# Sorting edges by node block: ranks counted per lane instead of per edge tile, four chunks to a unit

## What was changed

A unit becomes four chunks, so that there are 101. `rank` no longer sums over all edges ahead in the four tiles: it adds the lower triangular product of the four tiles, which for each lane (partition) counts the edges of each block in the lanes ahead, in one 196-column result per unit. What precedes an edge within its own lane is found by comparing block numbers of neighbouring tiles (`same_lane`) and added to all places after the pass. The three step columns are multiplied in one matmul per chunk and lie in four PSUM banks in place of two; the node products move to banks 2 and 3. The splitting of the attributes into second and third parts is cut into 101 pieces each, which ScalarE and GpSimd do during the ranking pass. The row part is made by ScalarE during the counting. `index_now` is filled for four chunks at once.

```diff
-UNIT = 2 * TILES
+UNIT = 4 * TILES
...
-    UNITS = CHUNKS // 2
+    UNITS = CHUNKS // 4
...
-            for n in range(2):
-                pool.wait_ge(s_part, n + 1)
-                g.tensor_tensor(attr_s, attr_s, pay[:, :, ATTR_AT + n:PARTS:3], ALU.subtract).then_inc(s_rest, 1)
...
+            def take_first(d):
+                cols = ds(d * UNIT, UNIT)
+                g.tensor_tensor(attr_s[:, cols, :], attr_s[:, cols, :], pay[:, cols, ATTR_AT:PARTS:3], ALU.subtract).then_inc(s_rest1, 1)
+            def take_second(d):
+                cols = ds(d * UNIT, UNIT)
+                pool.wait_ge(s_part2, d + 1)
+                g.tensor_tensor(attr_s[:, cols, :], attr_s[:, cols, :], pay[:, cols, ATTR_AT + 1:PARTS:3], ALU.subtract).then_inc(s_rest2, 1)
...
-                    pool.wait_ge(s_ranked, 2 * d - 2)
...
+                    pool.wait_ge(s_ranked, d - 1)
                 g.tensor_tensor(diag[r][0:EDGES], spread(ident_two[0:EDGES, :], 1, SLOTS4),
                                 spread(diag_of[0:EDGES, ds(d * SLOTS4, SLOTS4)], 2, NB), ALU.mult).then_inc(s_diag, 1)
...
+            with pool.Fori(2, UNITS // 2) as i:
                 for r in range(2):
                     spread_offsets(i * 2 + r, r)
-            if CHUNKS // SLOTS4 % 2:
-                spread_offsets(CHUNKS // SLOTS4 - 1, 0)
+                    take_first(i * 2 + r)
+                    take_second(i * 2 + r - 3)
...
+            act.wait_ge(s_rowlow, 1)
+            a.activation(pay[:, :, 0], row_i, ACT.Relu, bias=1.0).then_inc(s_rowpay, 1)
             act.wait_ge(s_attr, 32)
-            for n in range(3):
-                if n:
-                    act.wait_ge(s_rest, n)
-                a.activation(pay[:, :, ATTR_AT + n:PARTS:3], attr_s, ACT.Copy).then_inc(s_part, 1)
+            a.activation(pay[:, :, ATTR_AT:PARTS:3], attr_s, ACT.Copy).then_inc(s_part1, 1)
...
-                    act.wait_ge(s_index, c - 3)
+                    act.wait_ge(s_index, c - 7)
                 a.activation(from_run[r][0:EDGES, :], iota[0:EDGES, :], ACT.Sign, bias=edge_at[0:EDGES, ds(c, 1)]).then_inc(s_from, 1)
+            def second_parts(d):
+                cols = ds(d * UNIT, UNIT)
+                act.wait_ge(s_rest1, d + 1)
+                a.activation(pay[:, cols, ATTR_AT + 1:PARTS:3], attr_s[:, cols, :], ACT.Copy).then_inc(s_part2, 1)
+            def third_parts(d):
+                cols = ds(d * UNIT, UNIT)
+                act.wait_ge(s_rest2, d + 1)
+                a.activation(pay[:, cols, ATTR_AT + 2:PARTS:3], attr_s[:, cols, :], ACT.Copy).then_inc(s_part3, 1)
...
+            def unit(u, r, n, first=False, parts=2):
+                for h in range(SLOTS4):
+                    compare_runs(u * SLOTS4 + h, r % 2 * 4 + h, first and r < 2)
+                    if r % 2 == 0 and h == 1 and n is not None and not (first and r == 0):
+                        copy_rows(n - 1, first and r == 2)
+                if r % 2 == 0 and n is not None and not (isinstance(n, int) and n >= NB):
+                    copy_nodes(n, first and r == 0)
+                if parts > 0:
+                    second_parts(u - 1)
+                if parts > 1:
+                    third_parts(u - 5)
...
-                a.activation(index_now[k], run_index[:, ds(c, 1)], ACT.Copy)
+                if k == 0:
+                    a.activation(index_now[h], run_index[:, ds(c, SLOTS4)], ACT.Copy)
                 a.activation(sorted_pay[k], psum[:, k, 0:RUN * PARTS], ACT.Copy).then_inc(s_out, 1)
...
+            v.tensor_scalar(row_i, row_i, P - 1, None, ALU.bitwise_and).then_inc(s_rowlow, 1)
+            v.tensor_scalar(is_real, block_i[:, FULL:COLS], NB - 0.5, None, ALU.is_lt)
             with dve.Fori(1, COUNTS // 2) as i:
                 for h in range(2):
                     mark_counted(i, h)
...
-            v.tensor_scalar(row_i, row_i, P - 1, None, ALU.bitwise_and).then_inc(s_v, 1)
-            v.tensor_scalar(is_real, block_i, NB - 0.5, None, ALU.is_lt).then_inc(s_v, 1)
-            v.memset(pay[:, :, 1], 0.0)
...
-            v.scalar_tensor_tensor(out=pay[:, :, 0], in0=row_i, scalar=1.0, in1=is_real, op0=ALU.add, op1=ALU.mult).then_inc(s_rowpay, 1)
-            dve.wait_ge(s_dst, 32)
-            dve.wait_ge(s_rowpay, 1)
-            v.tensor_scalar(row_i, col_i, BITS, None, ALU.arith_shift_right).then_inc(s_colsplit, 1)
-            dve.wait_ge(s_colsplit, 1)
-            v.tensor_scalar(col_i, col_i, P - 1, None, ALU.bitwise_and).then_inc(s_colsplit, 1)
...
+            dve.wait_ge(s_dst, 32)
+            dve.wait_ge(s_rowpay, 1)
+            v.tensor_tensor(pay[:, FULL:COLS, 0], pay[:, FULL:COLS, 0], is_real, ALU.mult).then_inc(s_pays, 1)
+            v.tensor_scalar(row_i, col_i, BITS, None, ALU.arith_shift_right).then_inc(s_colsplit, 1)
+            dve.wait_ge(s_colsplit, 1)
+            v.tensor_scalar(col_i, col_i, P - 1, None, ALU.bitwise_and).then_inc(s_colsplit, 1)
...
+            v.memset(same_lane, 0.0).then_inc(s_same, 1)
+            dve.wait_ge(s_same, 1)
+            v.tensor_tensor(lane_count[:, :, 1:4], of_lane[:, :, 1:4], of_lane[:, :, 0:3], ALU.is_equal).then_inc(s_same, 1)
...
+            v.tensor_copy(steps[0:EDGES, :, 0], psum[0:EDGES, 4, 0:CHUNKS])
+            v.tensor_copy(steps[0:EDGES, :, 1], psum[0:EDGES, 6, 0:CHUNKS])
+            v.tensor_copy(steps[0:EDGES, :, 2], psum[0:EDGES, 5, 0:CHUNKS]).then_inc(s_tables, 1)
...
+            v.tensor_tensor(same_far, of_lane[:, :, 2:4], of_lane[:, :, 0:2], ALU.is_equal).then_inc(s_same, 1)
...
+            dve.wait_ge(s_same, 3)
+            v.tensor_tensor(lane_count[:, :, 2:4], lane_count[:, :, 2:4], same_far, ALU.add).then_inc(s_same, 1)
+            dve.wait_ge(s_same, 4)
+            v.tensor_tensor(same_far[:, :, 0], of_lane[:, :, 3], of_lane[:, :, 0], ALU.is_equal).then_inc(s_same, 1)
+            dve.wait_ge(s_same, 5)
+            v.tensor_tensor(lane_count[:, :, 3], lane_count[:, :, 3], same_far[:, :, 0], ALU.add).then_inc(s_pos, 1)
...
-                    dve.wait_ge(s_pos, u - 1)
-                v.tensor_tensor(picked[r % 2], psum[:, r, 0:NB * UNIT].rearrange("p (t k) -> p t k", k=NB), of_unit[r],
-                                ALU.mult).then_inc(s_picked, 1)
+                    dve.wait_ge(s_pos, u)
+                bank = psum[:, r % 2, 0:SLOTS4 * NB].rearrange("p (c k) -> p c k", k=NB)
+                v.tensor_tensor(picked[r % 2].rearrange("p (c t) k -> p c t k", t=TILES), spread(bank, 2, TILES),
+                                of_unit[r].rearrange("p (c t) k -> p c t k", t=TILES), ALU.mult).then_inc(s_picked, 1)
...
-            dve.wait_ge(s_pos, UNITS)
+            dve.wait_ge(s_pos, UNITS + 1)
+            v.tensor_tensor(pos_i, pos_i, same_lane, ALU.add).then_inc(s_pos, 1)
+            dve.wait_ge(s_colpay, 1)
+            dve.wait_ge(s_pos, UNITS + 2)
...
-            at_run = psum[:, 6:8, :].rearrange("p b c -> p (b c)")[:, 0:2 * CHUNKS].rearrange("p (c n) -> p c n", n=2)
-            v.tensor_tensor(run_index, at_run[:, :, 0], spare_of, ALU.add).then_inc(s_idx, 1)
+            at_run = psum[:, 4:8, :].rearrange("p b c -> p (b c)")[:, 0:4 * CHUNKS].rearrange("p (c n) -> p c n", n=4)
+            v.tensor_tensor(run_low, at_run[:, :, 2], spare_of, ALU.add).then_inc(s_idx, 1)
             v.tensor_scalar(carry_to, at_run[:, :, 1], -1.0, None, ALU.add).then_inc(s_idx, 1)
+            dve.wait_ge(s_idx, 1)
+            v.tensor_tensor(run_index, at_run[:, :, 0], run_low, ALU.add).then_inc(s_idx, 1)
...
-            dve.wait_ge(s_part, 3)
+            dve.wait_ge(s_part1, 1)
+            dve.wait_ge(s_part2, UNITS)
+            dve.wait_ge(s_part3, UNITS)
+            dve.wait_ge(s_pays, 2)
             dve.wait_ge(s_colpay, 1)
-            dve.wait_ge(s_idx, 2)
...
-            def rank(u, d, r, first=False):
-                bank = psum[:, r, 0:NB * UNIT].rearrange("p (c t k) -> p c t k", c=2, k=NB)
-                of = of_unit[r].rearrange("p (c t) k -> p c t k", c=2)
+            at_run = psum[:, 4:8, :].rearrange("p b c -> p (b c)")
+            def rank(u, r, first=False):
+                bank = psum[:, r % 2, 0:SLOTS4 * NB].rearrange("p (c k) -> p c k", k=NB)
+                of = of_unit[r].rearrange("p (c t) k -> p c t k", t=TILES)
                 pe.wait_ge(s_marked, u + 1)
-                if not first:
-                    pe.wait_ge(s_picked, u - 3)
-                t.matmul(bank, lower_b, of, start=True, stop=False, skip_group_check=True)
-                for n in range(TILES - 1):
-                    t.matmul(bank[:, :, n + 1:TILES, :], ones_b, spread(of[:, :, n, :], 2, TILES - 1 - n),
-                             start=False, stop=False, skip_group_check=True)
-                pe.wait_ge(s_diag, d + 1)
-                t.matmul(bank, ones_b[0:EDGES, :], spread(diag[r // 2][0:EDGES, r % 2 * 2:r % 2 * 2 + 2, :], 2, TILES),
-                         start=False, stop=True, skip_group_check=True).then_inc(s_ranked, 1)
```

(149 more changed lines are left out.)

41 lines of the change are left out of this document (19 added, 22 removed).

## The program it belongs to

```python
row, col = edge_index[0], edge_index[1]
r_vec, dist = edge_attr_tensor[:, :3], edge_attr_tensor[:, 3:4]
xj = node_features[col]
...                                   # m0, m1: products of xj, r_vec, dist and small weights
msg = jnp.concatenate([m0, m1.reshape(e, 96)], axis=-1)
agg = jax.ops.segment_sum(msg, row, num_segments=n)
...                                   # u0, u1: bilinear products of node_features and agg
return node_features + upd            # then layernorm(x + this)
```

## Baseline

| what | value |
| --- | --- |
| time, median of 3 runs | 3716.21 us (3708.18 to 3723.03) |
| profiled execution, its own time | 3724.59 us |
| its span in the trace | 3722.8 us |
| busy: PE, DVE, ACT, POOL | 3095.6, 3403.0, 2150.0, 2449.3 us |
| granted TensorE clock, mean | 0.92 of full speed |
| attribute splitting (ACT L635, POOL L580), start to end | 16.0 to 89.4 us |
| ranking pass, first to last `mark` (L1008) | 167.9 to 505.6 us |
| sort, first to last `spread_records` (L1079) | 515.6 to 1076.9 us |

### One profiled run, no edit

How to read it: one execution, slowest core, us unless ns; L and a number is a source line. 1 busy time by engine, 2 the same in 40 slices (tenths; PEclk the granted TensorE clock), 3 DMA queues, 4 the chain that set the end, 5 groups by cost and what they waited for, 6 DMA issues and landing times.

```text
span 3722.8 us, 83283 instructions
## 1 busy us (share of the span) xinstructions
PE 3095.6 (83%) x18620; PEld 2409.9 (65%) x18620; DVE 3403.0 (91%) x7488; ACT 2150.0 (58%) x7984; POOL 2449.3 (66%) x2242
## 2 busy tenths in 40 slices
PE   5699976767756779998888998899999888999887
PEld 4477743333336667777777777777777777777764
DVE  7688999999965559999999999999999999999988
ACT  4245569999962335555555555555555555555554
POOL 3011147777766777777777777777777777777760
PEclk9977877787778999999999999999999999999998
DMA  3011111111136666666565566656666555655671
GB/s 139 7 44 47 47 38 47 45 47 47 47 114 172 180 176 165 161 160 158 153 161 157 158 157 159 160 155 161 157 159 160 159 159 155 160 157 155 159 140 26
DMA packets 272714, 466.08 MB, mean 125 GB/s; under 512 B 156777, under 2 KB 181821, under 8 KB 272317
## 3 DMA queue, kind: packets, MB, share of 16 engines
q0 software_dynamic: 122496, 419.30, 41.5%
q1 hardware_dynamic: 149949, 44.44, 5.2%
HBM read 414.61 MB, written 48.97 MB: 125 GB/s over the span
## 4 chain that ended last, share of the span: by engine, by line
DVE 28%; issue 27%; PE 27%; DVEq 9%; POOL 6%; DMA 2%; SPq 1%; POOLq 1%; ACT 0%; ACTq 0%
DVEq L1129 6%; PE psum L1475 5%; PE psum L1476 4%; DVE space L1133 4%; DVE space L1195 3%; POOL edge_table L604 3%; DVE space L1208 3%; POOL space L617 3%; PE psum L1478 3%; DVE space L1139 3%; DVE space L1180 2%; DVE space L1151 2%; PE psum L1385 2%; PE psum L1512 2%; DVE space L910 2%
## 5 line engine op out<-in xcount | busy, mean ns | idle before, releaser
L617 POOL DMA_INDIRECT space<-node_table,space x1712 | 1919.2, 1121 | 635.9 <-issue 430.9
L815 ACT ACTIVATE space<-psum,space 128x64 f32<-128x64 f32 x3136 | 706.6, 388 | 965.3 <-PE psum L1512 898.5
L1475 PE MATMUL psum<-space 128*128 128x192 f32 x3424 | 932.1, 355 | 334.5 <-DVE space L1151 334.2
L1475 PEld LDWEIGHTS psum<-space 128*128 128x128 f32 x3424 | 537.8, 197 | 441.1 <-DVE space L1133 359.6
L1476 PE MATMUL psum<-space 128*128 128x160 f32 x3424 | 766.0, 306 | 0.0
L750 ACT ACTIVATE space<-space 128x160 f32<-128x160 f32 x1712 | 602.3, 451 | 272.9 <-DMA space<-node_table,space 230.2
L1478 PE MATMUL psum<-space 128*128 128x96 f32 x3424 | 626.8, 266 | 0.0
L1476 PEld LDWEIGHTS psum<-space 128*128 128x128 f32 x3424 | 625.5, 196 | 0.0
L1478 PEld LDWEIGHTS psum<-space 128*128 128x128 f32 x3424 | 576.9, 196 | 0.0
L604 POOL DMA_INDIRECT edge_table<-xall x404 | 437.4, 1083 | 144.8 <-issue 125.2
L1512 PE MATMUL psum<-space 128*128 128x512 f32 x784 | 410.0, 606 | 0.0
(11 more groups left out here) (241 smaller groups left out, 4946.7 us busy)
## 6 DMA issues: line engine op xcount, KB each, us to landing
space<-node_table,space POOLq DMA_INDIRECT x1712
node_table<-space SPq DMA_DIRECT2D x48, 224.0 KB
edge_table<-space SPq DMA_DIRECT2D x8, 888.0 KB, 19.9
space<-edge_table SPq DMA_DIRECT2D x428, 16.0 KB
edge_table<-xall POOLq DMA_INDIRECT x404, 2.4
space<-in_x_dram SPq DMA_DIRECT2D x49, 80.0 KB, 1.8
xall<-in_x_dram SPq DMA_DIRECT2D x1, 3840.0 KB
out_dram<-space SPq DMA_DIRECT2D x49, 66.2 KB
```

The lines of the kernel that those rows point to most:

```text
L617: g.indirect_dma_start(out=feat[r][:, j, :], out_offset=None, in_=nodes, in_offset=bass.IndirectOffsetOnAxis(ap=col_of[r][:, j:j + 1].bitc ...
L815: last = a.activation(prod_ss[h][:, :, n2 * (BANK // S) + k], psum[:, n % SRING, k * S:(k + 1) * S], ACT.Copy, scale=agg0[p][:, at:at + 1])
L1475: t.matmul(to, hot[r][:, j, :], feat[r][:, j, 0:SUMS], start=(n == 0), stop=False, skip_group_check=True)
```

## On the chip

Run time went up by 0.52%.

The changed kernel takes 3738.32 us (median of 6 runs, 3737.26 to 3740.59), the kernel before 3721.39 us (median of 6 runs, 3708.18 to 3724.44). The ratio is 1.0052, 95% interval 1.0036 to 1.0068: slower by half a per cent. The profiled execution took 3738.41 us with a span of 3736.6 us.

What follows compares the result with a forecast made beforehand. The prediction took VectorE to bound the ranking pass and GpSimd's indirect writes the sort. Savings of 65 (pass) + 8 (start) - 2 (addition) + 4 (sort) = 75 us gave 3641 us, range 3605 to 3685.

Steps and rivals of the forecast that it cites:

- VectorE alone would set the pace of the pass: Ranking pass: TensorE waits go, VectorE takes 2.57 to 2.77 us per four chunks, 260 to 280 us in all; 65 us saved.
- VectorE's 0.2 us of waiting for two chunks: Ranking pass before the change: VectorE's idle time per unit, read as waiting for the last ranking matmul, expected to go.
- The fixed part of pick and reduce: Ranking pass: some 150 ns of each instruction assumed independent of size, giving about 965 and 955 ns for 784 values.
- ScalarE at 2.3 to 2.8 us for four chunks: Ranking pass: ScalarE's four compares of 394 ns plus two short copies per unit, put just under VectorE.
- About 8 us less before the pass: Start: the long row-part operation leaves VectorE's chain and small neighbour comparisons join, saving about 8 us.
- the mean of 848 ns for a mark over 784 values: Ranking pass: VectorE's mark was priced at 848 ns, what the same form costs in the counting.
- The addition at the end: After the ranking pass: an added step costing 2 us.
- The sort gains 4 us at most: Sort: ScalarE loses three of four index copies, but GpSimd's indirect writes set the 1.40 us cadence; 4 us less.
- The strongest way to a slower kernel: Ranking pass: attribute pieces make ScalarE pace setter, 3.5 us per four chunks, 354 us, ending near 3728 us; slower chance 0.03.

## Looking back

### Why the prediction was wrong

The kernel was forecast at 3641 us, 75 us faster, and came out 17 us slower.

**The main cause is the order of ScalarE's program in the ranking pass.** ScalarE copies the products of the node features between its compares, and those copies wait for TensorE, while TensorE's index matmuls wait for the compares behind them. With the changed kernel's same instructions, but the node rows copied after the four compares of a unit and the turned nodes after those of the next unit, the kernel took 3623.7 us in place of 3738.3; the pass fell from 382 to 269 us. A turn of eight chunks took 7.91 us before that move and 5.61 us after it, both with TensorE at its lower clock (weight loads of 0.15 us), so this is the order's price and not the clock's. It is more than all that the forecast missed.

That order was there before the change, but taking turns was not yet the limit. The same move in the kernel before took it from 3721.1 to 3687.0 us, and mostly by way of the clock: in either order a turn took 7.6 us where 0.55 was granted, with TensorE busy all the time; where 1.00 was granted it took 6.09 us in the old order and 5.80 in the new; and the mean granted clock rose from 0.79 to 0.93. That taking turns became the limit because the ranking work got shorter is argued, not shown: the old kernel had two units of long ranking matmuls between the node products and the index matmuls that wait for ScalarE, the new one has one unit of short ones.

**The step that failed: VectorE alone would set the pace of the pass, once TensorE's columns fell from 2,744 to 980 for four chunks.** The forecast took VectorE's 0.2 us of waiting for two chunks as a sign of too much TensorE work. In the kernel before that was so, but only in the turns at the lower clock, where TensorE was busy 7.57 of 7.57 us. With less work its busy time in a turn fell to 6.15 us, and the turn did not follow: it took 7.91 us, since TensorE and ScalarE now waited for each other. VectorE stood 119.8 us ahead of its picks, where it had stood 40.1, and four chunks took 4.0 us in place of the 2.6 to 2.8 forecast. The price of VectorE's work itself was right: with ScalarE's order changed the pass took 268.8 us, within the 260 to 280 us forecast, at 2.7 us for four chunks. The fixed part of pick and reduce, guessed at 150 ns, comes out of the two sizes as 143 and 136 ns (557 and 971 ns, 547 and 958 ns for 392 and 784 values); doubled by its own rule, the reduce would have been 944 ns and not the 955 written, which moves nothing.

**What the clock adds, and why the kernel became slower and not only no faster.** In the changed pass TensorE idles 22% of the time. Its 128-column bf16 weight loads take 0.15 us there; in the kernel before they took 0.15 us where the granted clock was 0.50, and 0.10 us where it was 1.00. So it worked at the lower level, 1.2 GHz, and the node products at the head of each turn took 2.8 us. With 808 useless matmuls added the kernel took 3691.6 us, 47 us less, and the pass 338.7 us, as long as in the kernel before (337.7). The kernel before had about every second turn at the higher level, 6.09 us; the changed one has none. Against the old turns at the lower level, 7.57 us, those of 7.91 us make some 17 us of the 44.6 us by which the pass grew, and the lost fast turns the rest (an estimate from these turns). The forecast left the clock out. What holds the clock down is not shown: gaps alone are not it, since with ScalarE's order changed TensorE was busy 93% of the time at a granted 0.57.

**ScalarE at 2.3 to 2.8 us for four chunks, just under VectorE.** It was busy 50% of 4.0 us, 2.0 us, so it was no limit by its work. The forecast asked how much each engine does in a unit and never what each instruction stands behind.

**About 8 us less before the pass.** Mis-sized: the first mark came 35.1 us earlier. The forecast counted the row part and missed the attribute splitting. In the kernel before, GpSimd's two whole-array subtractions took 14.7 us each on the mean, and each held a VectorE mark of the counting for about as long. This timeline is of the kernel before, two marks merged in its first row:

```profile
30.33 14.84 DVE L910 TENSOR_TENSOR space<-space 128x784 bf16<-128x784 bf16 x2 [0.46 <-PE psum L1336]
30.69 14.06 POOL L580 TENSOR_TENSOR space<-space 128x6464 f32<-128x6464 f32 x1 [23.93 <-ACT space L635]
```

With the splitting whole again in the changed kernel, the first mark went back from 132.8 to 161.2 us. So 28 of the 35 us come from the pieces; the other 7 are near the 8 forecast. The same blocked marks spoiled a price: the mean of 848 ns for a mark over 784 values held two instructions of 14 to 15 us; undisturbed, that form in the counting takes 567 ns, and the mark of the changed pass, with another operand layout, 966 ns. That 848 came within 118 ns of 966 is luck: the blocked marks made a form that was too cheap look dearer. The Trainium skill, page SBUF — State Buffer, section Who interferes with whom, says that a VectorE instruction with two SBUF inputs contends with a GpSimd instruction that reads SBUF, and that the later one waits until the first is done; the trace agrees, with two marks that together take 14.84 us, not twice 0.57, beside a subtraction of 14.06 us.

**The addition at the end costs 2 us.** From the last mark to the first spread it is 7.3 us more, 17.3 in place of 10.0: the addition is 1.84 us, and the last picks and placings are of 784 values.

**The sort gains 4 us at most, since GpSimd's writes set its cadence.** Right: 560.9 us in place of 561.3, though ScalarE does 303 copies fewer. GpSimd's writes took 1,088 ns each before and 1,086 after.

**The strongest way to a slower kernel: the attribute pieces make ScalarE the pace setter, 3728 us.** The direction is what came, and nearly the time, but not the mechanism: ScalarE was busy 50% of the pass, the pieces cost the pass 18 us, and the pass without them is still 364 us.

### What to carry to other kernels

Before taking work from an engine that shows 96% busy, follow single periods of the loop in the timeline, with the granted clock of each. Here the mean hid periods of 7.6 us at the lower clock, bound by TensorE, and of 6.1 us at the higher, bound by VectorE. Then draw who would wait for whom once the work is gone: if two engines wait for each other by the order of their programs, less work leaves these waits, and the period can even grow (here from 6.7 to 7.9 us on the mean for eight chunks). In an engine's program put what waits for another engine's slowest step behind everything that this other engine waits for; here that reordering alone was worth 34 us before the change and 115 us after it. After such a move look at the clock too: before the change most of the gain came by way of it. And split a mean by its extremes before pricing with it: two of 101 instructions made 567 ns into 848.

### What the runs showed of the hardware

The record of TensorE's clock can hide its level. In the changed pass the granted clock reads 1.00 in every stretch, but a 128-column weight load took 0.15 us (changed kernel, timeline):

```profile
304.71 0.15 PEld L1453 LDWEIGHTS psum<-space 113*128 113x128 bf16 x1
```

In the kernel before the same kind of load (windows of 1 us, then the timeline) took 0.15 us where 0.50 is granted and 0.10 us where 1.00 is:

```profile
300.00:301.00 1.00, 1.00 (x7) 0.61 (x6) 0.00 (x0) 0.90 (x3) 0.00 (x0) 0.50 0.00 0
...
306.00:307.00 1.00, 1.00 (x11) 0.82 (x11) 1.00 (x4) 0.35 (x1) 0.00 (x0) 1.00 0.00 0
```

```profile
300.51 0.15 PEld L1388 LDWEIGHTS psum<-space 113*128 113x128 bf16 x1
...
306.75 0.10 PEld L1388 LDWEIGHTS psum<-space 113*128 113x128 bf16 x1
```

The changed kernel with only the node rows copied later shows it within one pass: the record reads 1.00 up to 410 us and 0.50 from 415 us on, and the ranking matmuls' weight loads take the same time on both sides (200 to 400 us, then 420 to 460 us):

```profile
L1451 PEld LDWEIGHTS psum<-space 128*128 128x128 bf16 x236 | 36.5, 155 | 4.5
...
L1451 PEld LDWEIGHTS psum<-space 128*128 128x128 bf16 x46 | 7.1, 155 | 0.9
```

So the 1.00 of the changed pass stands for 1.2 GHz. Only loads in the same place of the program may be compared: those of the index matmuls (L1458) take 0.10 us after a pause in this same pass. TensorE idled 22% of that pass, in several gaps of every turn. Where the duration of one known instruction and the granted clock disagreed here, the duration was the safer reading. The Trainium skill, page TensorE: Matmul & The Clock Gate, section What's actually happening, says that the slower state is the default and that activity releases it; the run with added matmuls agrees, with weight loads down from 152 to 123 ns on the mean. With ScalarE's order changed TensorE was busier still, 93% in place of 88%, and yet was granted 0.57 in place of 0.82.

Adding 808 matmuls made the changed kernel 47 us faster, and the fastest kernel of all, at 3623.7 us, ran its pass at a granted clock of 0.57. A high granted clock was no sign of a good pass, nor a low one of a bad.
